# State-space rows: TensorE makes the injection from turned du and a diagonal of B, and sums over states on sixteen 32x32 tiles

### What does this kernel compute?

```python
u_bld = jnp.transpose(u, (0, 2, 1))          # u: causal convolution of 4 taps over time
x_dbl = jnp.einsum('bld,ed->ble', u_bld, xproj_w)
dt = x_dbl[..., :r]
Bm = x_dbl[..., r:r + n]
Cm = x_dbl[..., r + n:]
delta = jax.nn.softplus(jnp.einsum('blr,dr->bld', dt, dtproj_w) + dtproj_b)
A = -jnp.exp(A_log)
deltaA = jnp.exp(delta[..., None] * A)
deltaBu = delta[..., None] * Bm[:, :, None, :] * u_bld[..., None]
def step(h, inp):
    dA, dBu, c = inp
    h = dA * h + dBu
    y = jnp.einsum('bdn,bn->bd', h, c)
    return (h, y)
...
y = jnp.transpose(ys, (1, 0, 2)) + u_bld * D_skip
```

### What does the change do?

The injection is made on TensorE: du is turned (time on partitions), and for each tile and each quarter of time a 128x128 block of turned du is multiplied by a diagonal matrix of B, made by ScalarE from the identity with a scale for each partition. The result lands in one of three banks, which the scan reads. B is turned too. The sum over states goes on sixteen products of 32x32 stationary tiles, as do convolution (four row tiles by four column tiles) and skip; the channels within the block are reordered so that each quarter of the partitions carries another tile's channels, and the weights are reordered on the host. du takes the buffer of relu, and duT shares sig. The preparation of the next row starts one or two states earlier, and B and C are projected before delta.

```diff
-    W_CONV, W_DT, W_DL, W_BC, USES = 0, NC, NC + 1, 2 * NC + 1, 2 * NC + 2
+    W_CONV, W_DT, W_BC, W_BT, W_DL, W_DU, USES = 0, NC, NC + 1, NC + 2, NC + 3, 2 * NC + 3, 3 * NC + 3
+    FILLS = 3
+    quarter = [slice(q * 32, q * 32 + 32) for q in range(P // 32)]
...
-        du = sb("v_dut", [P, NC, T], stack=st)
         delta = [sb(f"v_delta{j}", [P, NC, T], stack=st) for j in range(2)]
         relu = sb("v_relu", [P, NC, T], stack=st)
+        du = relu
+        duT = [sb("v_duT", [P, NT, C], stack=st), sig]
+        bd = [sb(f"v_bd{s}", [P, NT, P], stack=st) for s in range(2)]
+        bT = [sb(f"v_bT{s}", [P, NT, 2 * NS], stack=st) for s in range(2)]
...
+        eye = sb("v_eye", [P, 32], stack=st)
+        diag = sb("v_diag", [P, NC, TAPS, 32], stack=st)
+        ddiag = sb("v_ddiag", [P, NC, 32], stack=st)
...
-        ps_y, ps_w, ps_b, ps_d = psum[0:4], psum[4], psum[5], psum[6:8]
+        ps_y, ps_w, ps_d = psum[0:4], psum[4], psum[5:8]
...
                     for j in range(TAPS):
-                        mm = pe.matmul(ps_w[:], diag[:, c, j, :], R[:, b * NC + c, j:j + T],
-                                       start=j == 0, stop=j == TAPS - 1)
+                        for r in range(NC):
+                            mm = pe.matmul(ps_w[quarter[r], :], diag[quarter[c], r, j, :],
+                                           R[quarter[c], b * NC + r, j:j + T], start=j == 0, stop=j == TAPS - 1)
                     mm.then_inc(v_w, 1)
...
+                def turn_b(b):
+                    pe.wait_ge(v_bc, ZERO + b + 1)
+                    for tt in range(NT):
+                        mm = pe.transpose(ps_w[:, tt * 2 * NS:(tt + 1) * 2 * NS], bcT[:, tt * P:tt * P + P],
+                                          ident[0:2 * NS, 0:2 * NS])
+                    mm.then_inc(v_w, 1)
...
+                def turn_du(b, tt):
+                    if tt:
+                        pe.wait_ge(v_dt, ZERO + b * NC + tt)
+                    else:
+                        pe.wait_ge(v_du, ZERO + b + 1)
                     for c in range(NC):
-                        mm = pe.matmul(ps_w[0:2 * NS, :], xw[:, c, DTR:], u[:, c, :], start=c == 0, stop=c == NC - 1)
+                        mm = pe.transpose(ps_w[:, c * P:c * P + P], du[:, c, tt * P:tt * P + P], ident[:])
                     mm.then_inc(v_w, 1)
-                def spread(m):
-                    pe.wait_ge(v_bc, ZERO + m // NS + 1)
-                    if m:
-                        pe.wait_ge(v_db, ZERO + m)
-                    n = m % NS
-                    pe.matmul(ps_b[:], ident[:, n:n + 1].to_broadcast([P, P]), bcT[:], start=True, stop=True
-                              ).then_inc(v_b, 1)
+                def fill(m, c):
+                    k = m * NC + c
+                    if m % NS == 0 and c == 0:
+                        pe.wait_ge(v_dt, ZERO + (m // NS + 1) * NC)
+                    if c == 0:
+                        pe.wait_ge(v_bd, ZERO + m + 1)
+                    if k >= FILLS:
+                        pe.wait_ge(v_h, ZERO + k - FILLS + 1)
+                    for tt in range(NT):
+                        mm = pe.matmul(ps_d[k % FILLS][:, tt * P:tt * P + P],
+                                       duT[m // NS % 2][:, tt, c * P:c * P + P], bd[m % 2][:, tt, :], start=True, stop=True)
+                    mm.then_inc(v_f, 1)
+                def add_up(m):
+                    b, n = m // NS, m % NS
+                    if n == 0:
+                        if b:
+                            pe.wait_ge(v_out, ZERO + b * NC)
+                        else:
+                            pe.wait_ge(d_x, ZERO + NB * NC)
+                    pe.wait_ge(v_hc, ZERO + m + 1)
+                    for r in range(NC):
+                        for c in range(NC):
+                            mm = pe.matmul(ps_y[r][quarter[c], :], eye[quarter[r], :], hC[m % 2][quarter[r], c, :],
+                                           start=n == 0, stop=n == NS - 1, skip_group_check=True)
+                    mm.then_inc(v_y, 1)
+                def skip(b):
+                    for r in range(NC):
+                        for c in range(NC):
+                            mm = pe.matmul(ps_y[r][quarter[c], :], ddiag[quarter[r], c, :], u[quarter[r], c, :],
+                                           start=False, stop=False, skip_group_check=True)
+                    mm.then_inc(v_skip, 1)
                 def row(b):
+                    more = b + 1 < NB
                     for n in range(NS):
                         m = b * NS + n
-                        if m + 2 < ALL:
-                            spread(m + 2)
-                        if n == 0:
-                            if b:
-                                pe.wait_ge(v_out, ZERO + b * NC)
-                            else:
-                                pe.wait_ge(d_x, ZERO + NB * NC)
-                        pe.wait_ge(v_hc, ZERO + m + 1)
-                        for c in range(NC):
-                            mm = pe.matmul(ps_y[c][:], ident[:], hC[m % 2][:, c, :], start=n == 0, stop=n == NS - 1,
-                                           skip_group_check=True)
-                        mm.then_inc(v_y, 1)
-                        if n == 1:
-                            for c in range(NC):
-                                mm = pe.matmul(ps_y[c][:], ddiag[:, c, :], u[:, c, :], start=False, stop=False,
-                                               skip_group_check=True)
-                            mm.then_inc(v_skip, 1)
-                        if b + 1 < NB:
-                            if 2 <= n < 2 + NC:
-                                convolve(b + 1, n - 2)
+                        fill(m, 0)
+                        fill(m, 1)
+                        if m >= 2:
+                            add_up(m - 2)
+                        if n == 2:
+                            skip(b)
+                        fill(m, 2)
+                        if more:
+                            if n == 7:
+                                turn_b(b + 1)
+                            elif n in (12, 13):
+                                turn_du(b + 1, (n - 12) * 2)
+                        fill(m, 3)
+                        if more:
+                            if 1 <= n < 1 + NC:
+                                convolve(b + 1, n - 1)
+                            elif n == 5:
+                                project_dt(b + 1)
                             elif n == 6:
-                                project_dt(b + 1)
+                                project_bc(b + 1)
                             elif 7 <= n < 7 + NC:
                                 delta_of(b + 1, n - 7)
-                            elif n == 12:
-                                project_bc(b + 1)
+                            elif n in (12, 13):
...
+                def turned_b(b):
+                    act.wait_ge(v_w, ZERO + b * USES + W_BT + 1)
+                    act.activation(bT[b % 2][:].rearrange("p t n -> p (t n)"), ps_w[:, 0:NT * 2 * NS], ACT.Copy
+                                   ).then_inc(v_bt, 1)
+                def turned_du(b, tt):
+                    act.wait_ge(v_w, ZERO + b * USES + W_DU + tt + 1)
+                    if tt == 0 and b >= 2:
+                        act.wait_ge(v_f, ZERO + (b - 1) * NS * NC)
+                    act.activation(duT[b % 2][:, tt, :], ps_w[:], ACT.Copy).then_inc(v_dt, 1)
                 def row(b):
-                    act.wait_ge(v_dl, ZERO + b + 1)
+                    more = b + 1 < NB
+                    act.wait_ge(v_bt, ZERO + b + 1)
                     for n in range(NS):
                         m = b * NS + n
                         if m >= 2:
-                            act.wait_ge(v_h, ZERO + m - 1)
+                            act.wait_ge(v_f, ZERO + (m - 1) * NC)
+                        for tt in range(NT):
+                            ins = act.activation(bd[m % 2][:, tt, :], ident[:], ACT.Copy, scale=bT[b % 2][:, tt, n:n + 1])
+                        ins.then_inc(v_bd, 1)
+                        if more:
+                            if n == 8:
+                                turned_b(b + 1)
+                            elif n in (13, 14):
+                                turned_du(b + 1, (n - 13) * 2)
+                        if n == 0:
+                            act.wait_ge(v_dl, ZERO + b + 1)
+                        if m >= 2:
+                            act.wait_ge(v_h, ZERO + (m - 1) * NC)
                         for c in range(NC):
-                            ins = act.activation(dA[m % 2][:, c, :], delta[b % 2][:, c, :], ACT.Exp,
-                                                 scale=A[:, c, n:n + 1])
-                        ins.then_inc(v_da, 1)
-                        if b + 1 < NB:
-                            if 4 <= n < 4 + NC:
-                                convolved(b + 1, n - 4)
-                            elif n == 8:
```

(145 more changed lines are left out.)

### Where does the old version spend its time?

The page is one execution under the profiler, slowest core; times in us unless marked ns, Lnnn a source line. Parts: engine busy times, 40 slices in busy tenths (PEclk is TensorE's granted clock), DMA queues, the critical chain, the costliest instruction groups (busy, mean ns, idle before and its releaser), DMA issues. The chain is left out here.

```text
span 2630.2 us, 27239 instructions
## 1 busy us (share of the span) xinstructions
PE 2148.8 (82%) x8342; PEld 1126.8 (43%) x8343; DVE 1846.4 (70%) x2463; ACT 940.4 (36%) x1751; POOL 542.9 (21%) x322
## 2 busy tenths in 40 slices
PE   0579999976999889899899997869787977498873
PEld 0245555542543355555455564733232322143331
DVE  8689999971141068788788612359999999548865
ACT  1366666652200034344344321144444443222320
POOL 0100000001016310100100002715656555300000
PEclk9989999988999999999899998979898988799986
DMA  2513031203004353632622213711110111301001
GB/s 92 188 49 129 25 129 65 81 17 131 0 0 180 120 205 117 215 129 96 244 96 96 88 64 132 219 32 36 29 36 29 36 29 36 109 16 32 16 0 32
DMA packets 115022, 221.93 MB, mean 84 GB/s; under 512 B 11761, under 2 KB 28657, under 8 KB 114929
## 3 DMA queue, kind: packets, MB, share of 16 engines
q1 hardware_dynamic: 95216, 152.58, 17.4%
q0 software_dynamic: 19712, 68.17, 7.5%
HBM read 140.89 MB, written 79.82 MB: 84 GB/s over the span
## 5 line engine op out<-in xcount | busy, mean ns | idle before, releaser
L1421 POOL TENSOR_TENSOR v_hC<-v_h,v_c 128x2048 f32<-128x2048 f32 x64 | 300.7, 4698 | 259.5 <-DVE v_h L1645 259.5
L1645 DVE TENSOR_TENSOR_SCAN v_h<-v_dA,bank 128x512 f32<-128x512 f32 x256 | 311.3, 1216 | 15.0
L1492 PE MATMUL bank<-v_hC,ident 128*128 128x512 f32 x512 | 263.1, 663 | 14.7 <-DVE X L1642 10.9
L1200 PE MATMUL bank<-wg,xgT 128*128 x640 | 213.7, 478 | 28.6 <-DMA wd<-in_WdT 28.6
L1221 PE MATMUL bank<-wd,hT 128*128 (+1 forms) x480 | 221.2, 596 | 9.3 <-DVE hT L1295 9.1
L1580 ACT ACTIVATE v_dA<-v_delta,v_A 128x512 f32<-128x512 f32 x256 | 163.2, 709 | 151.8 <-DVE v_h L1645 151.8
L1206 PE MATMUL bank<-wu,xgT 128*128 x640 | 203.0, 460 | 0.0
L1492 PEld LDWEIGHTS bank<-v_hC,ident 128*128 128x128 f32 x512 | 110.4, 217 | 164.1 <-issue 145.6
L1649 DVE TENSOR_TENSOR bank<-v_dut,bank 128x512 f32<-128x512 f32 x256 | 171.8, 694 | 10.5 <-PE bank L1477 0.5
L1200 PEld LDWEIGHTS bank<-wg,xgT 128*128 128x128 f32 x640 | 125.5, 197 | 123.6 <-issue 75.4
L1477 PE MATMUL bank<-v_bcT,ident 128*128 128x512 f32 x128 | 78.5, 698 | 101.6 <-DVE bank L1649 100.5
(11 more groups left out here) (300 smaller groups left out, 3768.7 us busy)
## 6 DMA issues: line engine op xcount, KB each, us to landing
Xe_scratch<-zeros SPq DMA_DIRECT2D x16, 1280.0 KB, 11.5
xg<-Xe_scratch SPq DMA_DIRECT2D x80, 256.0 KB, 2.8
Ye_scratch<-ys SPq DMA_DIRECT2D x80, 256.0 KB, 2.0
v_c<-C_scratch SPq DMA_DIRECT2D x64, 256.0 KB, 3.2
wg<-in_WgT POOLq DMA_DIRECT2D x16, 704.0 KB, 5.8
wu<-in_WuT POOLq DMA_DIRECT2D x16, 704.0 KB, 7.1
wkb_f<-in_f SPq DMA_DIRECT2D x32, 256.0 KB, 2.8
wd<-in_WdT POOLq DMA_DIRECT2D x16, 512.0 KB, 7.4
```

The source lines that it names most:

```text
L1200: mm = pe.matmul(ps_g[p][:, 0:I], xgT[p][:, c, :], wg[:, bass.ds(par * GW + c * I, I)], start=c == 0, stop=c == NC - 1)
L1421: pool.tensor_tensor(hC[m % 2][:], h[m % 2][:], ring[m % RING][:].rearrange("p (o t) -> p o t", o=1).to_broadcast([P, NC, T]), ALU.mult).t ...
L1492: mm = pe.matmul(ps_y[c][:], ident[:], hC[m % 2][:, c, :], start=n == 0, stop=n == NS - 1, skip_group_check=True)
L1645: return dve.tensor_tensor_scan(h[m % 2][:, c, :], dA[m % 2][:, c, :], ps_d[c % 2][:], 0.0, ALU.mult, ALU.add)
```

### How long did it take before?

| | |
|---|---|
| time, median of 3 (lowest to highest) | 2622.06 us (2619.06 to 2622.82) |
| profiled execution: time, span | 2631.74 us, 2630.2 us |
| PE busy | 2148.8 us (82%) |
| DVE busy | 1846.4 us (70%) |
| ACT busy | 940.4 us (36%) |
| POOL busy | 542.9 us (21%) |
| the four products du = delta * u (L1655) start | from 1746.0 to 2136.2 us, so 130 us apart |
| last add of the block's output to X (L1642) starts | 2275.3 us |
| busy in 1894 to 2017 us: PE, DVE, ACT, POOL | 103.64, 116.59, 52.88, 71.31 of 123 us |
| granted clock there | 0.92 |

### Faster or slower?

The edit saved 2.2% of the run time.

The changed kernel takes 2564.41 us (2560.01 to 2568.73), the kernel before 2622.44 us in the same series: ratio 0.9775, 95% interval 0.9762 to 0.9788, so 58.0 us less. The prediction had 2544 us, 78 less.

What follows compares the result with a forecast made beforehand. TensorE was to become the limit in the first three rows, with VectorE near its own limit in the last. Savings of 3 x 17 + 42 = 93 us, less 15, gave 78 us net: 2544 us, between 2495 and 2590 us.

Steps and rivals of the forecast that it cites:

- Tiles of different quarters overlap, the sum costs 1.5 us and not 3.4: Sum over states on TensorE: its sixteen 32x32 tiles were expected to overlap, taking 1.5 us instead of 3.4.
- TensorE becomes the limit, 5.3 us a state: First three rows: TensorE was expected to need about 5.3 us a state, 85 us a row, and become the limit.
- The last row saves 42 us, from 130 to 88: Last row, with no next row to prepare: expected to fall to about 88 us, VectorE near its own limit.
- Each preparing row takes 113 us, 17 less: Each of the first three rows: TensorE's states plus preparation were put at about 113 us, against 130 before.
- the 28 us for the preparation: TensorE in each of the first three rows: some 28 us claimed for convolution, projections and turns.
- 15 us for a lower clock, the turns ahead of row 0, and waits: 15 us off the gain for lower granted clock, turning du ahead of row 0, and waits where preparation outlasts three banks.

### Why was the prediction right in direction and 20 us too low?

The main cause is shown. Before, VectorE set the pace, injecting and scanning in order, 7.78 us a state. The change takes the injection off it, and the tiled sum makes room for the injection on TensorE; a bare state then takes 4.84 us. Each half alone brings nothing. The sum on tiles alone, in the kernel before, gave 2624.54 us against 2621.86. The changed kernel with its sum put back on four full-size products gave 2688.59 us, 2.5% slower than before. Both together gave 2564.41.

- *Tiles of different quarters overlap, the sum costs 1.5 us and not 3.4.* Right: sixteen 32x32 products of 512 columns take 1.14 us in all. The forecast had inferred the overlap from the attention, whose tiles overlap along rows alone or along columns alone. By the Trainium skill (TensorEngine Tiling (Array Packing), Tiling Modes) the array can be run as sixteen 32x32 tiles that load weights and multiply independently of each other; the trace agrees, with 1.14 us for sixteen tiles where four full-size products of 512 columns take 3.60.
- *TensorE becomes the limit, 5.3 us a state.* Right in kind: in the last row it has no gap, with a quarter of its injection products left out a state takes 4.65 us, and with the sum on full-size products 7.01. The size was 4.84: 1.07 for the sum, 3.77 for the injection products.
- *The last row saves 42 us, from 130 to 88.* The saving came: 41.2 us over fifteen steps between GpSimd's products, 118.8 against 77.7. The sizes did not: with a bare state of each kernel added, to make sixteen, the row took 126.6 us before and 82.5 after, and the two misses roughly cancel.
- *Each preparing row takes 113 us, 17 less.* This is the step that failed: it took 119.3 us, and three rows saved 32 us instead of 51. The forecast added up TensorE's work only. It charged nothing for VectorE's product of delta and u, at 2.27 us in the kernel before, which took 6.43 us in the three places inside the rows, since it now starts while GpSimd's product runs and ends 2.15 us after that has ended; scans, turns and injection products stood still behind it. GpSimd's products lay 13.3 us apart there. With that product started one state later (and the turns of du behind it), together with GpSimd's next one, it took 2.27 us, a row 113.1 us and the kernel 2543.29 us: 21 us less, of which 18.5 lie in the states around the product. In the kernel before the same meeting had cost GpSimd 1.86 us (6.39 instead of 4.53), at an engine that waited anyway.
- That the row then comes to the forecast 113 us is luck. TensorE's own work in such a row adds up to about 105 us: the bare states were put 0.46 us too high, 7 us a row, while the 28 us for the preparation came as forecast. Of the 14 us above that, the late product makes 6. Another 3 to 5 lie in the states with a convolution: undisturbed they take 8.60 us, but two in each row take longer, 10.15 and 10.15 in the middle row, 11.75 and 10.2 in the others. In the middle row's, the eight 128x128x128 injection products behind the convolution take 3.30 us and not 2.05, at a mean granted clock of 0.73 between its levels of 2.4 and 1.2 GHz, with TensorE busy without a break before it; the clock is 1.00 in the nine us ahead. No run isolated this. The rest is short waits, 1.57 us a row for ScalarE's diagonal behind its table load.
- *15 us for a lower clock, the turns ahead of row 0, and waits.* The start alone took 15.4, so the term had nothing left for waits. B and C are projected and turned before delta, so the delta sum begins 6.4 us later, counted from the start of the token combination. Then come four turns of du, one at a time at 1.8 us each (1.11 on TensorE, 0.60 on ScalarE, at a granted clock of 0.50, the lower level, after TensorE had stood idle for 10 us), a sigmoid with its table load, and the diagonals. The lower clock did not come in the block as a whole: the two later preparing rows had 0.96 and 0.93 against 0.92 and 0.93 before, the last row 0.98 against 0.87, and only the first row less, 0.86 against 0.90. This is read from the traces; no run changed it.

### What carries over to other kernels?

When an engine is relieved of half its work, price the next two engines by their shortest possible state as well: here TensorE stood at 4.84 us a state, and GpSimd and VectorE allowed 4.65 when a quarter of TensorE's injection products was left out, so little more could be had in the bare states. A tiling that brings nothing alone can be what lets another move pay. A VectorE product with both inputs in SBUF that used to start together with a GpSimd product must be looked at again when the order of work changes: put it where it starts first and the engine off the path pays, not where GpSimd has begun and VectorE pays the rest of that product.

### What did the runs show of the hardware?

A VectorE product with both inputs in SBUF and GpSimd's product shut each other out, and the one that starts first wins: VectorE's product of 128x2048 f32 took 2.27 us started 0.25 us ahead of GpSimd's, and 6.43 us started 2.1 us into it; GpSimd's took 6.4 us instead of 4.53 in the first case. Scans of VectorE that read one input from PSUM ran at 1.21 us beside GpSimd's product throughout. By the Trainium skill (SBUF — State Buffer, SBUF: two separate sides) the shared port pair is an exclusive lock held for a whole instruction, also for a VectorE operation with two SBUF inputs against a GpSimd one that reads SBUF; the traces agree, in both orders, with the times above.

In the last row the first full-size weight load behind the tiled sum starts 0.84 us after the last small one, in every state. The trace names a scan as its releaser. With the sum on four full-size products in its place, the loads of the injection products followed at 0.24 us. By the Trainium skill (TensorEngine Tiling (Array Packing), Key Properties) a change of tiling mode drains the engine; the trace fits that, as the load starts when the sum is all but over, 1.07 us into its 1.14. No run separates the drain from another cause.
